# SyncE issues the far load of AW once the head load is in

## The chip, the cores and the metric

The kernel runs on the 8 cores of one Trainium2 chip. Each core does one eighth of the batch and none speaks to another. The metric is the device time in microseconds of the slowest core; it is given as a median of several runs.

## The reference

```python
# inputs_A, inputs_B: (512, 32, 64) f32, W: (32, 64, 64) f32
proj = jnp.einsum('bfe,fde->bfd', inputs_A, W)
p = proj[:, :, None, :] * inputs_B[:, None, :, :]
return p.reshape(512, 32 * 32, 64)
```

Each field f of A is projected by its own 64 x 64 matrix. The projected vector of every field is then multiplied, element by element, with every field of B. The output has 512 x 1024 x 64 floats, 134 MB in all and 16.78 MB on each core, against 1.57 MB of input on each core: the kernel writes over ten times what it reads.

## The kernel before, in words

A core has 64 rows of the batch. SBUF's 128 partitions hold the 64 rows twice: the lower half goes with the first 16 fields of B, the upper half with the other 16. The 32 fields of A are taken as 16 pairs; the two fields of a pair lie in the two halves of the contracted partitions.

**Loads.** SyncE issues four (L73 to L76), in this order and one behind the other: `head` (the first pair's A and W, and four fields of B, 192 KB), `b_rest` (the other twelve fields of B, 384 KB), `aw_near` (A and W of pairs 1 to 3, 192 KB) and `aw_far` (A and W of pairs 4 to 15, 768 KB). Each has its own semaphore. SyncE's last instruction (L77) waits for all stores.

**GpSimd** waits for `aw_far` and copies its A part twice side by side into `a_twice` (L90), so that one matmul per field fills all 128 rows of PSUM. Pairs 0 to 3 don't use this: they take two matmuls of 64 rows (L116).

**TensorE** works in four groups: pair 0 (waits for `head`), pairs 1 to 3 (wait for `aw_near`), pairs 4 to 7 (wait for the copy) and pairs 8 to 15. Each group has two PSUM banks of its own, and one semaphore `proj_ready` counts finished groups. The matmuls of the last two groups stand in L112.

**VectorE** multiplies (L129) in 17 pieces: pair 0 is cut into a piece over four fields of B (needs `head`) and one over twelve (needs `b_rest`); each further pair is one piece of 128 x 2048 products, 1,024 KB. A piece waits for nothing but its group of projections and, at the start, B. All products of a core have room in SBUF, so VectorE never waits for a store.

**ScalarE** issues the 17 stores (L84), each when its piece is ready. Stores thus go through ScalarE's DMA queue (q10 in the profile) and loads through SyncE's (q1).

Of the kernel before, what the change touches and what calls it, by code (L numbers as in the profile page):

```python
# [36 lines left out]
def projected_pairwise_products(nc, head, b_rest, aw_near, aw_far, out):  # L37
# [5 lines left out]
    with ExitStack() as ctx:  # L43
# [3 lines left out]
        def sem(name):  # L47
            return ctx.enter_context(nc.semaphore(name))
# [10 lines left out]
        head_loaded = sem("head_loaded")  # L59
# [10 lines left out]
        @block.sync  # L70
        def _(sp):
            in_head = AW + HEAD_G * E
            sp.dma_start(head_sb[:, 0:in_head], head[:, :]).then_inc(head_loaded, 16)  # L73
            sp.dma_start(head_sb[:, in_head:], b_rest[:, :]).then_inc(b_rest_loaded, 16)  # L74
            sp.dma_start(aw_sb[:, 0:NEAR, :], aw_near[:, :, :]).then_inc(aw_near_loaded, 16)
            sp.dma_start(aw_sb[:, NEAR:, :], aw_far[:, :, :]).then_inc(aw_far_loaded, 16)  # L76
            sp.wait_ge(stored, 16 * len(PIECES))  # L77

# [42 lines left out]
        @block.vector  # L121
        def _(dve):
            def multiply(n, q, k):
                _, g0, g1 = PIECES[n]
                a, z = SPANS[n]
                shape = [P, 2, g1 - g0, E]
                proj = ps_proj[:, q, :, k * E:(k + 1) * E].rearrange("p h (o e) -> p h o e", o=1)
                b = head_sb[:, AW + g0 * E:AW + g1 * E].rearrange("p (o g e) -> p o g e", o=1, e=E)
                nc.vector.tensor_tensor(  # L129
                    products[:, a:z].rearrange("p (h g e) -> p h g e", h=2, e=E),  # L130
                    proj.to_broadcast(shape), b.to_broadcast(shape),
                    ALU.mult).then_inc(products_ready, 1)

            n = 0
            for q, pairs in enumerate(GROUPS):
                dve.wait_ge(proj_ready, q + 1)
                for k, j in enumerate(pairs):
                    while n < len(PIECES) and PIECES[n][0] == j:
                        if n == 0:
                            dve.wait_ge(head_loaded, 16)  # L140
                        elif n == 1:
                            dve.wait_ge(b_rest_loaded, 16)
                        multiply(n, q, k)
                        n += 1
# [42 lines left out]
```

## Time and profile before

| | us |
|---|---|
| median of 3 runs | 59.03 (58.55 to 59.09) |
| the profiled execution | 59.03 |
| its longest span (core 3) | 57.2 |
| spans of the 8 cores | 56.5 to 57.2 |
| VectorE busy | 35.4 (62%) |
| TensorE busy | 6.8 (12%) |
| GpSimd busy | 1.7 (3%) |
| moved by DMA on the core | 18.35 MB, mean 321 GB/s |

The span runs from the first to the last instruction of a core; the time of a run has 1.8 us more around it. Busy times are sums over an engine's instructions and say nothing on when they lie. A time "to landing" of a DMA is counted from its issue until its semaphore is complete. TensorE's granted clock is 1.0 of full on all cores. All times in the text are counted from the start of the core's span, and where no core is named, it is core 3, the slowest.

### The profile page before, as it was taken

How to read it: one execution, taken by the hardware profiler on the slowest of the kernel's cores; microseconds unless marked ns; L12 is line 12 of the kernel's file. 1: busy time of each engine (PE TensorE's matmuls, PEld its weight loads, DVE VectorE, ACT ScalarE, POOL GpSimd, SP SyncE). 2: the span in 40 equal slices, each digit the busy share in tenths (PEclk: the TensorE clock that was granted, in tenths of full speed). 3: DMA queues.
4: the chain of work that ended last, by engine and by line, in shares of the span. 5: the costliest groups of instructions: out<-in, count | busy, mean ns of one | idle time of the engine just before them, and what ended most of it. 6: DMA issues, size and time to landing. Idle time of an engine off the chain costs nothing.

```text
span 57.2 us, 228 instructions; the slowest of 8 cores (56.5 to 57.2 us)
## 1 busy us (share of the span) xinstructions
PE 6.8 (12%) x80; PEld 6.2 (11%) x80; DVE 35.4 (62%) x17; POOL 1.7 (3%) x5
## 2 busy tenths in 40 slices
PE   0030410099960000000000000000000000000000
PEld 0020400099950000000000000000000000000000
DVE  0009679999999999999999999999300000000000
POOL 1000001800000000000000000000000000000000
DMA  0696799999999999999999999999999999999940
GB/s 0 164 291 113 235 312 428 448 402 384 367 355 344 355 367 349 349 355 361 355 332 361 361 361 349 355 338 349 349 344 361 344 361 361 338 344 361 361 155 11
DMA packets 3024, 18.35 MB, mean 321 GB/s; under 512 B 336, under 2 KB 592, under 8 KB 1104
## 3 DMA queue, kind: packets, MB, share of 16 engines
q10 hardware_dynamic: 2448, 16.78, 82.5%
q1 hardware_dynamic: 576, 1.57, 10.5%
HBM read 1.57 MB, written 16.78 MB: 321 GB/s over the span
## 4 chain that ended last, share of the span: by engine, by line
DVE 54%; DMA 8%; DVEq 4%; PE 2%; SPq 1%; issue 0%
DVE products_sb L129 54%; DMA aw_sb<-aw_near 8%; DVEq L43 4%; PE ps_proj L116 2%; SPq L74 1%; SPq L73 1%
## 5 line engine op out<-in xcount | busy, mean ns | idle before, releaser
L129 DVE TENSOR_TENSOR products_sb<-ps_proj,head_sb 128x2048 f32<-128x2048 f32 (+2 forms) x17 | 35.4, 2155 | 5.1 <-PE ps_proj L116 5.1
L112 PE MATMUL ps_proj<-aw_sb,a_twice 64*128 64x64 f32 x48 | 5.4, 420 | 3.9 <-POOL a_twice L90 3.9
L112 PEld LDWEIGHTS ps_proj<-aw_sb,a_twice 64*128 64x128 f32 x48 | 5.2, 328 | 4.1 <-POOL a_twice L90 4.1
L90 POOL COPY a_twice<-aw_sb 128x1536 f32<-128x1536 f32 x1 | 1.5, 1462 | 9.4 <-DMA aw_sb<-aw_far 9.4
L116 PE MATMUL ps_proj<-aw_sb 64*64 64x64 f32 x24 | 0.9, 320 | 2.2 <-DMA aw_sb<-aw_near 2.2
L116 PEld LDWEIGHTS ps_proj<-aw_sb 64*64 64x64 f32 x24 | 0.7, 216 | 2.4 <-DMA aw_sb<-aw_near 2.4
L116 PE MATMUL ps_proj<-head_sb 64*64 64x64 f32 x8 | 0.5, 339 | 3.8 <-DMA head_sb<-head 3.8
L116 PEld LDWEIGHTS ps_proj<-head_sb 64*64 64x64 f32 x8 | 0.3, 203 | 3.8 <-DMA head_sb<-head 3.8
L157 POOL MEMSET const-float32-0.0<- 128x1 f32 x1 | 0.1, 98 | 0.2 <-issue 0.2
L157 POOL MEMSET const-bfloat16-1.0<- 128x1 bf16 x1 | 0.1, 101 | 0.0
L157 POOL MEMSET const-uint8-127<- 128x1 uint8 x1 | 0.1, 101 | 0.0
L157 POOL MEMSET const-float32-1.0<- 128x1 f32 x1 | 0.1, 98 | 0.0
## 6 DMA issues: line engine op xcount, KB each, us to landing
products<-products_sb ACTq DMA_DIRECT2D x15, 1024.0 KB, 11.2
aw_sb<-aw_far SPq DMA_DIRECT2D x1, 768.0 KB, 7.7
products<-products_sb ACTq DMA_DIRECT2D x1, 768.0 KB, 5.9
head_sb<-b_rest SPq DMA_DIRECT2D x1, 384.0 KB, 3.7
products<-products_sb ACTq DMA_DIRECT2D x1, 256.0 KB, 5.6
head_sb<-head SPq DMA_DIRECT2D x1, 192.0 KB, 3.0
aw_sb<-aw_near SPq DMA_DIRECT2D x1, 192.0 KB, 4.8
```

The lines of the kernel that those rows point to most:

```text
L43: with ExitStack() as ctx:
L73: sp.dma_start(head_sb[:, 0:in_head], head[:, :]).then_inc(head_loaded, 16)
L74: sp.dma_start(head_sb[:, in_head:], b_rest[:, :]).then_inc(b_rest_loaded, 16)
L90: nc.gpsimd.tensor_copy(a_twice[:, :, :, :], once.to_broadcast([P, PAIRS - FAR, 2, ROWS])).then_inc(a_doubled, 1)
L112: last = nc.tensor.matmul(ps_proj[:, q, h, k * E:(k + 1) * E], both, w, start=True, stop=True)
L116: last = nc.tensor.matmul(ps_proj[half * ROWS:(half + 1) * ROWS, q, h, k * E:(k + 1) * E], a, w, start=True, stop=True)
L129: nc.vector.tensor_tensor(products[:, a:z].rearrange("p (h g e) -> p h g e", h=2, e=E), proj.to_broadcast(shape), b.to_broadcast(shape), A ...
L157: nc = bacc.Bacc("TRN2", target_bir_lowering=False, num_devices=CORES)
```

## The change

Ahead of the fourth load SyncE waits until the first has landed. Each load keeps its size, its place and its semaphore, and nothing else is changed.

```diff
             sp.dma_start(head_sb[:, 0:in_head], head[:, :]).then_inc(head_loaded, 16)
             sp.dma_start(head_sb[:, in_head:], b_rest[:, :]).then_inc(b_rest_loaded, 16)
             sp.dma_start(aw_sb[:, 0:NEAR, :], aw_near[:, :, :]).then_inc(aw_near_loaded, 16)
+
+            sp.wait_ge(head_loaded, 16)
             sp.dma_start(aw_sb[:, NEAR:, :], aw_far[:, :, :]).then_inc(aw_far_loaded, 16)
             sp.wait_ge(stored, 16 * len(PIECES))
```

## Rows read from the trace of the kernel before

**Rows 1.** Busy time by stage: stage and length, engines, granted clock, DMA share, GB/s.

```profile
1.00:2.00 1.00, 0.00 (x0) 0.00 (x0) 0.00 (x0) 0.00 (x0) 1.00 0.22 29
2.00:3.00 1.00, 0.00 (x0) 0.00 (x0) 0.00 (x0) 0.00 (x0) 1.00 0.86 263
3.00:4.00 1.00, 0.24 (x8) 0.24 (x8) 0.00 (x0) 0.00 (x0) 1.00 1.31 321
4.00:5.00 1.00, 0.26 (x8) 0.07 (x4) 0.68 (x2) 0.00 (x0) 1.00 0.84 83
5.00:6.00 1.00, 0.00 (x0) 0.00 (x0) 1.00 (x2) 0.00 (x0) 1.00 0.64 157
...
8.00:9.00 1.00, 0.00 (x0) 0.00 (x0) 1.00 (x1) 0.00 (x0) 1.00 0.98 383
...
16.00:54.00 38.00, 0.73 (x8) 0.54 (x6) 24.54 (x12) 0.00 (x0) 1.00 1.01 352
```

**Rows 2.** Three stores with their landings, one by one, and VectorE in order of time.

```profile
L84 ACTq DMA_DIRECT2D products<-products_sb x1: 338/338/338, 9.8 to 9.8; - x1
DMA to landing us min/median/max: 5.8/5.8/5.8
...
L84 ACTq DMA_DIRECT2D products<-products_sb x1: 339/339/339, 16.4 to 16.4; - x1
DMA to landing us min/median/max: 8.0/8.0/8.0
...
L84 ACTq DMA_DIRECT2D products<-products_sb x1: 338/338/338, 40.6 to 40.6; - x1
DMA to landing us min/median/max: 16.3/16.3/16.3
...
14.08 26.46 DVE L129 TENSOR_TENSOR products_sb<-ps_proj,head_sb 128x2048 f32<-128x2048 f32 x12
```

**Rows 3.** The page's chain that ended last, by line.

```profile
DVE products_sb L129 54%; DMA aw_sb<-aw_near 8%; DVEq L43 4%; PE ps_proj L116 2%; SPq L74 1%; SPq L73 1%
```

**Rows 4.** Order of time: start, us, engine, line, operation, count [idle before, releaser].

```profile
0.74 0.37 SPq L73 DMA_DIRECT2D head_sb<-head  x1
...
2.10 0.43 SPq L76 DMA_DIRECT2D aw_sb<-aw_far  x1
...
3.76 0.49 PE L116 MATMUL ps_proj<-head_sb 64*64 64x64 f32 x8 [3.76 <-DMA head_sb<-head]
...
5.05 13.88 ACTq L84 DMA_DIRECT2D products<-products_sb  x7
...
9.83 1.46 POOL L90 COPY a_twice<-aw_sb 128x1536 f32<-128x1536 f32 x1 [9.38 <-DMA aw_sb<-aw_far]
...
11.34 5.39 PE L112 MATMUL ps_proj<-aw_sb,a_twice 64*128 64x64 f32 x48 [3.93 <-POOL a_twice L90]
```

**Rows 5.** Core 4, order of time; core 0, stages; cores 1 and 6, chain.

```profile
4.14 0.49 PE L116 MATMUL ps_proj<-head_sb 64*64 64x64 f32 x8 [4.14 <-DMA head_sb<-head]
...
4.00:4.75 0.75, 0.22 (x8) 0.03 (x4) 0.46 (x1) 0.00 (x0) 1.00 0.00 0
...
1.62 5.91 DMA aw_sb<-aw_near
...
1.63 4.64 DMA aw_sb<-aw_near
```

**Rows 6.** Waits of SyncE's DMA queue: line, what it waited for, us, times, longest.

```profile
SPq L43 <- DMA products<-products_sb: 54.3, 1, 54.3
```

**Rows 7.** The page's DMA issues: count, KB each, us from issue to landing.

```profile
aw_sb<-aw_far SPq DMA_DIRECT2D x1, 768.0 KB, 7.7
...
products<-products_sb ACTq DMA_DIRECT2D x1, 256.0 KB, 5.6
...
aw_sb<-aw_near SPq DMA_DIRECT2D x1, 192.0 KB, 4.8
```

## The prediction, made before the change was run

> **What bounds the kernel now.** I read the DMA rate by stage first, then the stores' landings, then the first ten microseconds in order of time, and last the chain of waits.
>
> The rate by stage shows a full core from 16 to 54 us: DMA share 1.01 at 352 GB/s, while VectorE works only 24.5 of those 38 us [rows 1]. Sixteen of the 18.35 MB are stores. The stores' landings say the same: VectorE issues a piece every 2.2 us (twelve in 26.46 us), a piece is 1,049 KB, and at 352 GB/s it takes 2.98 us to write. So the backlog grows: the store issued at 9.8 lands after 5.8 us, the one at 16.4 after 8.0, the last, issued at 40.6, after 16.3, at 56.9 [rows 2]. That landing releases SyncE and is the end. The chain of waits names VectorE for 54% [rows 3], but it follows the last instruction's issue; VectorE is through at 40.5 and has room of many microseconds behind it. The time is therefore (bytes still to move) / 352 GB/s, plus whatever the DMA engines lose before they are full. Only two things can change it: lost or won DMA time before about 8 us, or a hole in the stores later, if VectorE starves longer than the backlog.
>
> Against the time: the profiled run took 59.03 us, the median of the three shown too; its longest span is 57.2, so 1.8 us lie around it and stay.
>
> **The change, part by part.** SyncE issues the far load at 2.10 us now; with the wait it issues it when the head load is in, which is when TensorE starts, 3.76 us [rows 4]. So the issue moves by 1.7 us, on core 4, where the head comes at 4.14, by 2.0 [rows 5]. The issue itself is one, before and after. Nothing else is queued behind it on SyncE but the wait for the stores, which lasts 54.3 us [rows 6]: cost nothing. The other three loads keep their places. ScalarE's and GpSimd's own queues hold only stores and the copy; neither instruction is touched.
>
> When could the far load's bytes move today? The SyncE queue carries head, b_rest, near and far in this order. The first three are 192 + 384 + 192 KiB = 786 KB. Summed from the rate by stage, the core has moved 29 + 263 + 321 + 83 = 696 KB by 5.0 us and 853 KB by 6.0 [rows 1]; 786 KB are passed at about 5.0 + 90/157 = 5.6 us. The near load, issued at 1.62, lands 4.8 us later at 6.4 [rows 7], some 0.8 after its last byte by this sum. So the far load, issued at 2.10, sits without moving until about 5.6 us, and lands at 9.8.
>
> When could they move after the change? The head load is issued at 0.74 and the core moves 29 KB in the second from 1.0 to 2.0, which at the 263 GB/s of the next second is the last 0.1 us of it: about 1.1 us from issue to first byte. So the far load is ready at 3.8 + 1.1 = 4.9 us, 0.7 us before its turn. On core 4 it is 5.2, and there too the near load comes late. The bound on the loss: if the engines don't keep step, some of what moved from 4 to 5 us (83 KB) was far's already; moved later it costs 83 / 352 = 0.24 us. The bound without any cover, if far had its turn at once and all of the shift counted, is 1.7 us. The nearest row is the sum of bytes, which says that there is cover, so I take 0.
>
> What could be won? From 4 to 6 us the core moves 240 KB in 2 us, which the 321 GB/s of the second before would do in 0.75: a hole of 1.25 us with loads outstanding. Core 0 shows it sharper: nothing at all from 4.00 to 4.75 us. If the pending far load made the hole, up to 1.25 us come back. But at 4.0 us the other three loads had 786 - 613 = 173 KB open themselves, and by the sum far had moved nothing. I take 0.
>
> **Is there room if the far load lands later?** The copy starts with it at 9.83 and takes 1.46; TensorE starts at 11.34 and does 48 matmul records in 5.39 us, so the 16 of the next four pairs are done at 13.14 [rows 4]. VectorE wants them at 14.08 [rows 2]: 0.94 us to spare. After that VectorE waits, but the stores have a backlog: the store at 16.4 lands after 8.0 us and the one at 9.8, with little ahead of it, after 5.8, so 2.2 us more. Together the far load may land 3.1 us later before the end moves; the largest delay of its issue is 2.0. The wait that the change may put on VectorE (up to 1.7 - 0.94 = 0.8 us) costs nothing at the end. If that cover were gone, 0.8 us would be the price.
>
> The rule against the change stands in the Trainium skill, DMA: Bandwidth & Descriptors, Rules for kernel authors: to overlap a DMA with compute, issue it early, so that its fixed cost is hidden. By that rule the late issue shows in full, as in the second rival. The sum above keeps it hidden behind the near load.
>
> Sum: 59.03 + 0 (SyncE) + 0 (0 to 0.24, uneven engines) - 0 (hole) = 59.0 us.
>
> **Rivals.** A difference under 1%, 0.6 us, is about what a measurement of this kernel can tell from no change; the three runs of before span 58.55 to 59.09.
>
> *Faster, the reads are relieved.* With far's reads out of the way, b_rest and near land sooner and the stores begin sooner. For it: the hole from 4 to 6 us; DMA share 1.31 in the second from 3 to 4, more than one packet open per engine [rows 1]; and near takes from issue 5.91 us on core 1 but 4.64 on core 6 [rows 5], so it can be 1.3 us quicker. Against it: far has not moved by then, and every core writes at the same 352 GB/s afterwards. 59.03 - 1.25 = 57.8 at most; half of it gives 58.4.
>
> *Slower, the stores queue behind a later far load.* The 256 KB store is issued at 5.05 and lands 5.6 us later at 10.65, after far's 9.8 though it is small [rows 4, 7]: it seems to have waited for far. If far's bytes start later, so do all stores, and what the engines idle is lost one for one. It decides where far's first byte comes after 5.6 us, that is, where issue to first byte is over 1.8 us instead of 1.1; the change is slower by over 1% from 2.4 us on. Up to 59.03 + 1.7 = 60.7; the likelier part of it is 59.7 to 60.2.
>
> *Slower, far comes behind the stores and VectorE starves.* The 256 and 768 KB stores (1,049 KB) take 2.7 us at 383 GB/s, the rate from 8 to 9 us. With the 1.7 of the later issue the far load lands 4.4 us later, 1.3 beyond the room: 60.3. Against it: today the small store lands after far, and it would still be issued 1.25 us behind it. The Trainium skill, DMA: Bandwidth & Descriptors, Queues, rings and completion order, says that each DMA engine takes turns between the queues that have work, which would let the stores in; the order of landings here doesn't show such turns.
>
> *The wait does nothing*, because the head is in by then: excluded, since SyncE is free for the far load at 2.10 us and the head is in at 3.76 [rows 4].
>
> **How the numbers follow.** Forecast, within 1% (its own range 58.5 to 59.5): 0.75. Reads relieved, over 1% faster: 0.13. Stores behind a late far load, over 1%: 0.10. VectorE starved: 0.02. The range 58.4 to 59.6 holds the 0.75 and the near edges of the faster and the slower case, some 0.06 more; the far ends, 57.8 and 60.7, stay out.
>
> **What would show it.** Far's issue at about 3.8 us in the order of time; near still landing near 6.4 (sooner: the relief is real); far landing at 9.8 to 10.3 (beyond 11.5: the second rival; beyond 13: the third); the small store landing at about 10.6; VectorE's stretch from 7.5 us on without a break of over 0.8; 352 GB/s after 16 us; the last store landing 16.3 us after its issue, or less by just what VectorE lost. The forecast is wrong if the DMA rate from 5 to 8 us is lower by more than 200 KB in sum, or higher by as much.

## The result, and the profile after

The changed kernel takes 59.70 us (median of 22 runs, 59.13 to 60.11), the kernel before 58.92 (22 runs, 58.44 to 59.36). The ratio is 1.0119, 95% interval 1.0092 to 1.0145: slower by 1.2%, 0.7 us. The forecast was no change, 59.0 us with a range of 58.4 to 59.6. The profiled run took 59.40 us. Ratios, here and below, leave out a run that lies over 1.5% above the fastest of its kernel; medians keep it.

The slowest core's first fourteen microseconds after, in order of time (start, us, engine, line, operation, count [idle before, releaser]); they answer to [rows 4]:

```profile
1.63 0.42 SPq L75 DMA_DIRECT2D aw_sb<-aw_near  x1
3.90 0.33 SPq L78 DMA_DIRECT2D aw_sb<-aw_far  x1
3.93 0.49 PE L118 MATMUL ps_proj<-head_sb 64*64 64x64 f32 x8 [3.93 <-DMA head_sb<-head]
...
5.21 13.54 ACTq L86 DMA_DIRECT2D products<-products_sb  x7
...
10.36 1.46 POOL L92 COPY a_twice<-aw_sb 128x1536 f32<-128x1536 f32 x1 [9.91 <-DMA aw_sb<-aw_far]
...
11.87 5.39 PE L114 MATMUL ps_proj<-aw_sb,a_twice 64*128 64x64 f32 x48 [4.91 <-POOL a_twice L92]
13.89 6.69 DVE L131 TENSOR_TENSOR products_sb<-ps_proj,head_sb 128x2048 f32<-128x2048 f32 x3 [0.17 <-PE ps_proj L114]
```

The far load is issued at 3.90 and its copy starts at 10.36, half a microsecond later than before. VectorE stands for 0.17 us at pair 4, and on this core alone.

The page's DMA issues after (KB each, us from issue to landing), beside [rows 7]:

```profile
aw_sb<-aw_far SPq DMA_DIRECT2D x1, 768.0 KB, 6.4
...
products<-products_sb ACTq DMA_DIRECT2D x1, 256.0 KB, 5.8
...
aw_sb<-aw_near SPq DMA_DIRECT2D x1, 192.0 KB, 4.4
```

The late issue makes far's own flight shorter, 6.4 us for 7.7, but not by all of its 1.8 us. The small store, issued at 5.2, lands at 11.0, still after far (10.3).

Now the stages after, to be read against [rows 1] (stage and length, engines, clock, DMA share, GB/s):

```profile
5.00:6.00 1.00, 0.00 (x0) 0.00 (x0) 1.00 (x2) 0.00 (x0) 1.00 0.77 89
6.00:7.00 1.00, 0.92 (x24) 0.73 (x24) 0.84 (x1) 0.00 (x0) 1.00 0.87 215
...
16.00:54.00 38.00, 1.26 (x12) 1.07 (x11) 24.36 (x12) 0.00 (x0) 1.00 1.01 352
```

From 16 us on nothing has changed: 352 GB/s. The loss is made before. One core's profile scatters, so I take all eight cores and the stage from 5 to 7 us. First the kernel before, in a second profile of it (experiment e9, its eight cores in order):

```profile
5.00:7.00 2.00, 0.40 (x16) 0.40 (x20) 1.53 (x1) 0.00 (x0) 1.00 0.93 260
5.00:7.00 2.00, 0.00 (x0) 0.00 (x0) 0.79 (x1) 0.00 (x0) 1.00 0.98 287
5.00:7.00 2.00, 0.51 (x20) 0.51 (x23) 1.22 (x1) 0.00 (x0) 1.00 0.77 233
5.00:7.00 2.00, 0.00 (x0) 0.00 (x0) 1.06 (x1) 0.00 (x0) 1.00 0.92 233
5.00:7.00 2.00, 0.69 (x24) 0.69 (x24) 1.27 (x1) 0.00 (x0) 1.00 1.08 287
5.00:7.00 2.00, 0.00 (x0) 0.00 (x0) 1.25 (x1) 0.00 (x0) 1.00 0.94 243
5.00:7.00 2.00, 0.00 (x0) 0.00 (x0) 1.07 (x1) 0.00 (x0) 1.00 1.07 263
5.00:7.00 2.00, 0.00 (x0) 0.00 (x0) 1.53 (x1) 0.00 (x0) 1.00 0.86 232
```

and the changed kernel:

```profile
5.00:7.00 2.00, 0.00 (x0) 0.00 (x0) 1.58 (x1) 0.00 (x0) 1.00 0.72 157
5.00:7.00 2.00, 0.08 (x4) 0.08 (x8) 0.59 (x1) 0.00 (x0) 1.00 0.91 234
5.00:7.00 2.00, 0.92 (x24) 0.73 (x24) 1.84 (x2) 0.00 (x0) 1.00 0.82 152
5.00:7.00 2.00, 0.87 (x24) 0.73 (x24) 1.23 (x2) 0.00 (x0) 1.00 0.93 141
5.00:7.00 2.00, 0.00 (x0) 0.00 (x0) 1.01 (x1) 0.00 (x0) 1.00 0.87 167
5.00:7.00 2.00, 0.00 (x0) 0.00 (x0) 0.98 (x1) 0.00 (x0) 1.00 0.53 147
5.00:7.00 2.00, 0.27 (x9) 0.28 (x12) 1.37 (x1) 0.00 (x0) 1.00 1.02 164
5.00:7.00 2.00, 0.00 (x0) 0.00 (x0) 1.05 (x1) 0.00 (x0) 1.00 0.71 195
```

The last two columns carry the case. The mean rate falls from 255 to 170 GB/s. The share falls less, from 0.94 to 0.81. It adds up how long the packets that start in the stage are open, over the time of sixteen engines; a packet that runs on past the stage counts in full where it starts, so a share can pass 1. Rate over share is then the rate at which the sixteen engines move bytes while they have a packet open: 270 GB/s before, 208 after. So part of the loss is engines without a packet, but the larger part is packets that are open longer.

Which packets these are can be told by their size, since a packet of far has 6,144 bytes and one of near 1,536. Summed over the eight cores and the same stage, far's packets move 258 and 268 GB/s over their own share in the two profiles of before and 167 and 188 in the two of the changed kernel. Near's are as quick as they were (277 and 269 against 287 and 303). The slow ones are far's first: its first sixteen packets on a core are open for 603 and 583 ns in the mean before and for 897 and 780 ns after. Its last sixteen take 234 ns in all four. Its very first packet starts at about the same time, at 4.9 and 4.5 us before and at 4.9 in both profiles after.

The next table has the means of the stage for every kernel whose far load is issued by about 4 us, with the KB that the average core has moved by 8 us, and with how much later than before the average core ends in the timed runs of the same session.

| kernel (profile) | far issued, us | share 5 to 7 | GB/s 5 to 7 | GB/s over share | KB by 8 us | cores' mean, us over before | ratio of times |
|---|---|---|---|---|---|---|---|
| before | 2.10 | 0.88 | 238 | 271 | 1408 | | 1 |
| before (e9) | 2.10 | 0.94 | 255 | 270 | 1499 | | |
| fixed delay (e10) | 2.57 | 0.88 | 220 | 249 | 1409 | 0.19 | 1.001 |
| fixed delay (e11) | 3.53 | 0.85 | 184 | 215 | 1365 | 0.49 | 1.0104 |
| changed | 3.2 to 3.9 | 0.81 | 170 | 208 | 1325 | | 1.0119 |
| changed (e1) | 3.2 to 3.6 | 0.92 | 201 | 218 | 1387 | 0.46 | 1.0091 |
| 64 KB early (e5) | 2.10 / 3.4 | 0.90 | 196 | 218 | 1405 | 0.22 | 1.0055 |
| 256 KB early (e4) | 2.10 / 3.6 | 0.86 | 221 | 257 | 1478 | 0.09 | 1.0029 |

The share scatters from profile to profile (0.81 and 0.92 for the same kernel), and so do the bytes by 8 us (1,408 and 1,499). The mean of rate over share scatters less (271 and 270, 208 and 218), though single cores of the changed kernel lie anywhere from 152 to 275, and it goes with the time, but for e5.

### The profile page after: what moved, and what is told of

Read it like the earlier page. It is cut to its first block, busy times and chain, and to the rows that moved or that the text cites. A ratio compares the mean times of both kernels' runs of the same rounds, so it can differ in the third digit from the quotient of the medians.

```text
span 57.6 us, 228 instructions; the slowest of 8 cores (56.4 to 57.6 us)
## 1 busy us (share of the span) xinstructions
PE 6.8 (12%) x80; PEld 6.2 (11%) x80; DVE 35.5 (62%) x17; POOL 1.7 (3%) x5
## 3 DMA queue, kind: packets, MB, share of 16 engines
q1 hardware_dynamic: 576, 1.57, 10.3%
## 4 chain that ended last, share of the span: by engine, by line
DVE 42%; issue 17%; DVEq 4%; PE 3%; POOLq 3%
DVE products_sb L131 42%; DVEq L43 4%; PE ps_proj L114 3%; POOLq L43 3%; POOLq L159 0%
```

## The experiments

Four theories were put to the test. **A**: the DMA engines run out of work before far's data can start. **B**: the wait makes the cores uneven, and only the slowest is later. **C**: the first packets of a load are slow, and an early issue hides this under the load ahead of it. **D**: some of a core's sixteen engines fall behind the others.

**e1, the changed kernel again.**

> The changed kernel itself, to have it beside the variants and more profiles of it. Theory A (the DMA engines run dry before the far load's data starts, and every core loses that time): the mean over the eight cores' spans is 0.4 to 0.8 us above that of the kernel before, like the slowest. Theory B (the cores get less even: some wait longer for the head than others, and the memory that they share serves the early ones first): the mean over the cores moves by under 0.25 us and the slowest core by 0.6 to 0.8. Theory C (the first packets of the far load are slow to start, and this start was covered by the near load): the data moved by 8 us on a core is 80 to 250 KB less than before, and far lands 0.3 to 0.6 us later. Ratio about 1.012 for all.

59.47 us against 58.99 (ratio 1.0091, 1.0056 to 1.0127). The mean over the cores' spans in the timed runs is 57.15 us against 56.69, the slowest core 57.68 against 57.17. In the runs of the result the changed kernel's mean is 57.03. So the average core is later, by 0.35 to 0.46 us (in e1 each core number by 0.29 to 0.63), and the slowest by 0.5 to 0.6. B is not the main thing. By 8 us the average core has moved 1,325 and 1,387 KB in its two profiles.

**e2, far after b_rest; e3, far after near.**

```diff
-            sp.wait_ge(head_loaded, 16)
+            sp.wait_ge(b_rest_loaded, 16)       # e2
+            sp.wait_ge(aw_near_loaded, 16)      # e3
```

> The far load is issued when b_rest has landed, about 5 to 6 us, instead of when the head has (3.7). Theory A and C: every further 1 us of issue costs nearly 1 us on every core, since far has had its turn by 5.6: 60.7 to 61.3 us, ratio 1.03 to 1.04. Theory B alone: the loss stays near 0.7 us, ratio 1.01 to 1.02, as the spread between the cores grows little. If the backlog of stores covered late loads, it would be 59.0 to 59.7.

> The far load is issued when the near load has landed, about 6.3 to 7.5 us. Theory A and C: stores now get in ahead of it, the engines are dry from about 5.6 until the small store's data; 61 to 62.5 us, ratio 1.035 to 1.06, and VectorE waits for the far pairs for 1 to 2 us. Theory B alone: ratio 1.01 to 1.02.

60.93 us (1.0286, 1.0235 to 1.0337) and 61.32 (1.0405, 1.036 to 1.0451). Lateness costs more the more there is of it. e2 came below the 1.03 expected of A and C and above B. Here the small store gets ahead of far and VectorE waits, as the third rival of the prediction has it; e2, slowest core:

```profile
12.90 1.46 POOL L92 COPY a_twice<-aw_sb 128x1536 f32<-128x1536 f32 x1 [12.46 <-DMA aw_sb<-aw_far]
...
16.44 4.49 DVE L131 TENSOR_TENSOR products_sb<-ps_proj,head_sb 128x2048 f32<-128x2048 f32 x2 [2.12 <-PE ps_proj L114]
```

The far load, issued at 5.96, lands 6.9 us later, and VectorE stands for 2.1 us at pair 4. No DMA time is lost by it, because the stores issued before keep the engines full in the meantime:

```profile
14.00:15.00 1.00, 0.58 (x6) 0.58 (x6) 0.32 (x1) 0.37 (x1) 1.00 1.04 440
15.00:16.00 1.00, 1.00 (x14) 1.00 (x12) 0.00 (x0) 0.00 (x0) 1.00 1.01 393
```

In e3 VectorE stands for 1.7 to 2.7 us, and the mean share is 1.00 or more in each microsecond from 11 to 18 us too. The loss of both lies before 11 us. The stages of e3 on its slowest core, far issued at 6.00, show the slow start of a read load in the open:

```profile
7.00:8.00 1.00, 0.00 (x0) 0.00 (x0) 1.00 (x2) 0.00 (x0) 1.00 0.89 43
8.00:9.00 1.00, 0.00 (x0) 0.00 (x0) 1.00 (x1) 0.00 (x0) 1.00 0.16 18
9.00:10.00 1.00, 0.00 (x0) 0.00 (x0) 1.00 (x2) 0.00 (x0) 1.00 0.86 123
10.00:11.00 1.00, 0.00 (x0) 0.00 (x0) 1.00 (x1) 0.00 (x0) 1.00 0.91 307
```

The packets behind these lines: eight of far's start between 7.0 and 7.3 us, and each stays open for 1.6 to 2.2 us; the ninth starts at 8.6. So half of the sixteen engines hold a packet that hardly moves, and the other half have none. No byte of this core's stores moves from 7 to 10 us: the small store is through by 6.5, and the next one's first packet starts at 11.2, behind far. The average core of e3 moves 95, 141 and 175 GB/s from 7 to 10 us.

**e4, 256 KB of far at once; e5, 64 KB at once.** The rest is issued once the head is in; the copy waits for both.

```diff
+            sp.dma_start(aw_sb[:, NEAR:NEAR + 4, :], aw_far[:, :, :]).then_inc(aw_far_loaded, 16)
             sp.wait_ge(head_loaded, 16)
-            sp.dma_start(aw_sb[:, NEAR:, :], aw_far[:, :, :]).then_inc(aw_far_loaded, 16)
+            sp.dma_start(aw_sb[:, NEAR + 4:, :], aw_far2[:, :, :]).then_inc(aw_far2_loaded, 16)
```

> The far load is split: pairs 4 to 7 (256 KB) are issued at once as in the kernel before, pairs 8 to 15 (512 KB) after the head is in; the copy waits for both. One more load of SyncE. Theory A: the first part keeps the engines in work until 5.6 + 0.8 us, so the loss is gone: 58.9 to 59.1, ratio 0.998 to 1.003. Theory B: SyncE's late issue is as uneven as in the changed kernel, so ratio 1.008 to 1.012. Theory C: if each load has a slow start of its own, the second one's is covered by the first one's data, ratio 1.000 to 1.004.

> As the split kernel, but only pair 4 (64 KB, 512 bytes a partition) is issued at once, and the other eleven pairs (704 KB) after the head is in. Theory A (engines dry until far's data can start): 64 KB cover some 0.2 us, and the runs so far put the loss at 0.35 us in the mean over the cores, so half or more of it is gone: mean of the cores 56.7 to 56.9 against 57.1, ratio 1.001 to 1.006. Theory C (each load starts slowly and needs data of another load beside it to cover about 1 us of start): 64 KB don't cover it, and the ratio stays at 1.008 to 1.012.

256 KB early: 59.03 us against 58.99 (1.0029, 1.0003 to 1.0055); mean over the cores 56.79 against 56.69. The wait for the head, its jitter and all, is still there, and about three quarters of the loss are gone. The first sixteen packets of the late part (4,096 bytes each) are open for 314 ns here, by the byte as much as 471 ns for far's whole-size packets: behind 256 KB of far they start faster than far itself does in either kernel. 64 KB early: 59.23 against 58.83 (1.0055, 1.0023 to 1.0086), mean 56.86 against 56.63: half of it. B falls with this. The half of 64 KB is what A expected; it does not exclude C, whose 1.008 was too high.

**e6, 256 KB at once and the rest after b_rest; e13, the same with two copies**, the first of pairs 4 to 7 alone.

```diff
-            sp.wait_ge(head_loaded, 16)
+            sp.wait_ge(b_rest_loaded, 16)
...
+            pool.wait_ge(aw_far_loaded, 16)     # e13
+            double(0, 4)
+            pool.wait_ge(aw_far2_loaded, 16)
+            double(4, PAIRS - FAR)
```

> Pairs 4 to 7 (256 KB) at once, pairs 8 to 15 (512 KB) once b_rest has landed (about 5.5 us) instead of the head. The whole far load issued then costs 2.9%. If what counts is only that the engines have load data to move until the late load starts (A, C), the 256 KB carry them from 5.6 to about 6.6, where the late load's first data come in: most of the 2.9% is gone, ratio 1.002 to 1.012. If the lateness itself costs, through VectorE's wait for the copy or through the stores that get ahead, the ratio stays at 1.02 or above.

> As the kernel with pairs 4 to 7 at once and pairs 8 to 15 after b_rest (ratio 1.0268), but GpSimd copies in two parts, the first as soon as pairs 4 to 7 are in, so that TensorE and VectorE don't wait for the late part at pair 4. If the cost there is VectorE's wait (the copy began at 11.3 and VectorE stood for 0.3 to 0.5 us on two cores), the ratio falls to 1.010 or below. If it is DMA time lost by the late part itself (stores get in ahead of it and it starts slowly), nothing changes: ratio 1.02 to 1.03.

60.42 us against 58.83 (1.0268, 1.0232 to 1.0304), the second of the two outcomes named: with 256 KB ahead, the late part still costs nearly what the whole late load costs in e2. Two copies: 60.15 against 58.84 (1.0177, 1.0124 to 1.0231). The slowest core gains about a third of the loss by the second copy (the ratio is that of four runs), but the average core gains nothing: it is 0.88 us later than before in both. In the profile of e6 VectorE stands at pair 4 on two cores alone, for 0.34 and 0.47 us, while the mean share is 1.00 or more from 12 us on. That VectorE's wait cost the third is therefore not shown. At least two thirds stay with the late part. The stores are there by then: the late part of e6 is issued at 4.4 to 5.9 us over the cores, the small store at about 5, so the part has stores beside it or ahead of it. How the rest divides was not settled.

**e7, a touch of far's rows; e8, stores held back.** Both start from e3.

```diff
+            sp.dma_start(touch[:, :, :], aw_far[:, 0:1, 0:16]).then_inc(touched, 16)   # e7
...
+            act.wait_ge(aw_far_loaded, 16)                                             # e8
             for n, (a, z) in enumerate(SPANS):
```

> As the kernel that issues far once near has landed (ratio 1.0405), with one small load more right behind near: 64 bytes of every row of far (8 KB) into a tile of its own, issued at 2.1 us. In that kernel's profile the far load is slow to start: 1 to 2.3 us for first packets, 95 to 175 GB/s from 7 to 10 us. If the start is slow because the rows are touched for the first time, the touch makes it quick: the rate from 7 to 10 us over 250 GB/s and the ratio 1.02 to 1.03. If it is slow because all engines of all cores start reading long rows at once, nothing changes: ratio 1.037 to 1.045.

> As the kernel that issues far once near has landed, but ScalarE issues no store before the far load has landed, so the far load has the DMA engines for itself. The time is not the point (it should be 1 to 3 us above 61.3), the far load's is. If the stores beside it make its start slow, it now takes 1.0 + 786 KB / 352 + 0.9 = 4.1 us from issue to landing instead of 6.4, and moves at 300 GB/s or more from its second microsecond. If the start is slow by itself, it takes 5 us or more, with under 200 GB/s in the first 1.5 us of its data.

The touch changes nothing: 61.58 us, 1.0433 (1.0379 to 1.0488). Rows read for the first time are not the reason. With the stores held (62.19 us, one run), far lands 4.9 us after its issue instead of the 6.7 of e3's slowest core (4.1 to 5.3 over the cores instead of 5.9 to 6.9). Its stages on the slowest core, issued at 6.28:

```profile
7.00:8.00 1.00, 0.22 (x10) 0.03 (x4) 1.00 (x2) 0.00 (x0) 1.00 0.83 154
8.00:9.00 1.00, 0.00 (x0) 0.00 (x0) 1.00 (x1) 0.00 (x0) 1.00 0.82 276
9.00:10.00 1.00, 0.00 (x0) 0.00 (x0) 1.00 (x2) 0.00 (x0) 1.00 0.69 289
```

The answer lies between the two expected. Alone, a load's first microsecond of data moves 154 / 0.83 = 186 GB/s over share and the next 337: a slow start is there without any store. Far's first sixteen packets are open for 521 ns in the mean over the cores, about as in the kernel before, and for 1,084 ns in e3, right behind the small store. So with a small store just ahead it is twice as long; why, the runs do not show.

**e9, the kernel before again.**

> The kernel before itself, for a second profile of it, as one profile showed cores at 57.0 us in the mean where the timed runs have 56.65. If the late far load costs DMA time in the first 8 us (A, C), a typical profile of before has moved 60 to 150 KB more by 8 us than the two of the changed kernel (1,325 and 1,387 KB), and its slowest of the sixteen engines is done 0.3 to 0.5 us earlier on the average core. If it costs by making the engines of a core uneven (D), the mean over the engines of the last store is the same in both and only the last engine comes later.

One run, 58.59 us. The cores' mean is 56.4 us where the first profile had 57.0; the timed runs stand between, at 56.69. It has moved 1,499 KB by 8 us, 112 to 174 more than the changed kernel. The mean of both profiles of before is 1,453 KB, of the changed kernel 1,356; 97 KB at 352 GB/s would be 0.28 us of the 0.35 to 0.46 that the average core loses. But the lead doesn't last. From 10 to 12 us this profile of before has a hole of its own, with a mean share of 0.81 at 335 GB/s (the first profile 0.94 and 389, the changed kernel 0.90 and 378, 0.94 and 393), and by 54 us before is ahead by 39 KB alone (17,918 and 18,040 KB against 17,925 and 17,955), 0.11 us.

What is left shows at the end, and there theory D has its sign. Each of the sixteen engines ends its part of the last store with a small packet. Over the eight cores these come at 55.37 and 54.98 us in the mean before and at 55.34 and 55.23 in the changed kernel, nearly the same. The last of the sixteen comes 0.73 and 0.52 us behind this mean before, 0.51 in e10, but 0.68 and 0.90 in the changed kernel, 0.86 in e11 and 1.1 to 1.2 in e6 and e13. With two profiles a side and this scatter D is not proven, but it is not excluded either, and it may be the larger part of how the slow start reaches the time.

**e10 and e11, a fixed delay.** SyncE waits for a memset on GpSimd, which is otherwise idle then, and not for the head.

```diff
-            sp.wait_ge(head_loaded, 16)
+            sp.wait_ge(late, 1)
...
+            nc.gpsimd.memset(idle[:, :], 0.0).then_inc(late, 1)   # 128x2048 in e10, 128x3200 in e11
```

> SyncE waits for a memset of 128x2048 on GpSimd ahead of the far load instead of for the head: a delay that is the same on all cores. From the copy (1536 columns in 1.46 us, begun at 0.4) the issue comes at about 2.4 us, or earlier if memsets are quicker, so 0.3 us or less late. Theory A, C and D: the far load is ready by 3.5 us, before any engine is through with the near load (4.2 at the earliest), so nothing is lost: ratio 0.998 to 1.002. If the two loads' landing on each other at the same engines in the first microseconds counts, it is above 1.003.

> The same with 128x3200: issue at about 3.4 to 3.5 us on all cores, about as late as in the changed kernel (3.2 to 3.9), but even and not tied to the head. Theory B (the unevenness between cores costs): ratio 1.000 to 1.005, with the cores as even as before. Theories A, C, D (lateness costs, whatever it is that SyncE waits for): ratio 1.006 to 1.012, mean over the cores 0.25 to 0.45 us above before.

The order of time of e10 and of e11:

```profile
0.74 1.80 POOL L93 MEMSET idle<- 128x2048 f32 x1 [0.29 <-POOLq L163]
...
2.57 0.33 SPq L81 DMA_DIRECT2D aw_sb<-aw_far  x1
```

```profile
0.74 2.76 POOL L93 MEMSET idle<- 128x3200 f32 x1 [0.29 <-POOLq L163]
...
3.53 0.33 SPq L81 DMA_DIRECT2D aw_sb<-aw_far  x1
```

Issued at 2.57 us the far load costs nothing that the time shows: 58.98 against 58.89 (1.001, 0.9979 to 1.004). The average core is already 0.19 us later, and far's first sixteen packets are open for 722 ns, between the 590 of before and the 840 of the changed kernel. Issued at 3.53 on every core it costs all: 59.46 against 58.89 (1.0104, 1.0048 to 1.016), the average core 0.49 us later, the first packets 808 ns. So it does not matter what SyncE waits for; it matters when it issues. The cost grows with the delay, and the slowest core shows it somewhere between 2.57 and 3.53 us. This ends B.

**e12, far issued by ScalarE at its start**, as a version that might beat both.

```diff
-            sp.dma_start(aw_sb[:, NEAR:, :], aw_far[:, :, :]).then_inc(aw_far_loaded, 16)
...
+            act.dma_start(aw_sb[:, NEAR:, :], aw_far[:, :, :]).then_inc(aw_far_loaded, 16)
             for n, (a, z) in enumerate(SPANS):
```

> From the kernel before, the far load is issued by ScalarE at its start (about 0.7 us) instead of by SyncE at 2.10, on the queue of the stores. If only lateness beyond some 2.6 us costs (A, C), earlier wins nothing by itself: ratio 0.997 to 1.003. If the far load slows the b_rest and near loads by running beside them instead of behind, near lands 1 us or more later and VectorE's first long pieces with it: ratio 1.003 to 1.015. If all reads side by side hide more of their slow starts, the core has moved over 1,600 KB by 8 us (1,408 and 1,499 in the two profiles of before) and the ratio is 0.99 to 0.997.

60.80 us against 58.84 (1.0332, 1.0294 to 1.037), worse than each expectation. The slowest core, in order of time:

```profile
0.74 0.40 ACTq L80 DMA_DIRECT2D aw_sb<-aw_far  x1
0.74 0.37 SPq L73 DMA_DIRECT2D head_sb<-head  x1
...
7.65 0.49 PE L116 MATMUL ps_proj<-head_sb 64*64 64x64 f32 x8 [7.65 <-DMA head_sb<-head]
8.15 1.46 POOL L90 COPY a_twice<-aw_sb 128x1536 f32<-128x1536 f32 x1 [7.70 <-DMA aw_sb<-aw_far]
```

The head, a quarter of far's size and issued at the same time on the other queue, is in at 7.65 us instead of 3.8 (5.05 to 7.65 over the cores), half a microsecond ahead of far. The reads as such go well (1,558 KB by 8 us on the average core, nearly all of them loads), but there is nothing to store: 144 and 66 GB/s on the average core in the ninth and tenth microseconds. No version tried beats the kernel before.

## Why the prediction was wrong

**The bound.** Right in the main. The rate of about 352 GB/s after 16 us and the stores as the end hold in every profile. The early microseconds are not the only place where DMA time is lost or won: from 10 to 12 us the share is 0.81 in one profile of before, and how far the last engine lags the others at the end differs by some 0.3 us from kernel to kernel.

**SyncE, and what is queued behind it.** Right: the issue at 3.90 us, nothing else moved.

**"Far is ready at 4.9 us, 0.7 us before its turn", cost 0.** This step failed: the term put at 0 measured 0.7 us. It summed a core's bytes into one moment for the turn, and took a load that is ready for one that runs. Two things were missing. The turn is not one moment: in the kernel before, far's first packet starts at 4.4 to 5.8 us over the cores (4.5 on core 3, where the prediction had it still until 5.6) and its sixteenth at 5.3 to 6.5. And a load's first packets are slow, the slower the later it is issued (590 ns for 2.10 us, 722 for 2.57, 780 to 897 for 3.2 to 3.9). Issued at 2.57 us or earlier, the core moves 249 to 271 GB/s over share from 5 to 7 us, at 3.2 to 3.9 us 208 to 218. Splitting the stage's loss by these factors: at before's 270, the changed kernels' mean share (0.87 over both) would have moved 235 GB/s against 246 of before, and did move 185. So about 11 of the 61 GB/s lost are idle engines (A) and about 50 slow packets (C). Counted moment by moment, packets are open on 0.91 and 0.96 of the engines before and on 0.86 and 0.89 after, which makes the idle part 16. This splits the rate of one stage, not the 0.7 us: how much of the time comes by the bytes and how much by engines that fall behind the others (D) is open.

**The bound of that step, 0.24 us.** Wrong with it. The average core loses 0.35 to 0.46 us. What the bound was for is small: of the 83 KB moved from 4 to 5 us 18 were far's on core 3, 10 on the average core, which is 0.05 us or less. The loss came another way, which had no term. The other end, 1.7 us, was left to a rival; had both ends held the range, the forecast would have been slower.

**The hole from 4 to 6 us, gain 0.** Right for this change, although far had begun to move by then on most cores: the near load lands 4.4 us after its issue on the slowest core, within what single cores showed before [rows 5, 7].

**VectorE's room.** Right. The 0.94 us to spare were used up, VectorE stood for 0.17 us, and that on one core. The room of 3.1 us held as well: in e2 and e3 far lands up to 3 us later than before and VectorE stands for up to 2.7 us, with the DMA engines full all the while. What e13 wins over e6 is on the slowest core alone and may have another cause.

**The signs.** Most of those named came true: far's issue at 3.90, its landing at 10.3, no break of VectorE over 0.8 us, and 105 KB less from 5 to 8 us on the average core where 200 were allowed. They were too coarse for a change of 0.7 us: 200 KB at 352 GB/s are 0.57 us, nearly all of it. Two missed by little: the small store lands at 11.0, not 10.6, and the last store 16.8 us after its issue, not 16.3.

**The rivals.** The one that happened is the second, the stores behind a later far load, given 0.10. Its sign and its place hold: the small store again lands after far, and its first packet starts at 8.25 and 8.10 us instead of 8.03 and 7.87. Its condition does not: it asked for a first byte later than 5.6 us, and far's first packet starts at 4.9 us on the average core, before and after; what came late was speed. That its price, 59.7 to 60.2 as the likelier part, just holds the measured 59.70 is therefore luck. The relief of the reads didn't show. The share of 1.31 given for it comes mostly of packets that run on past the stage: at no moment from 3 to 4 us are more than 18 open on a core of that profile.

**Against the Trainium skill.** e12 shows the head kept back by a far load that was issued at the same time on the other queue. The Trainium skill, DMA: Bandwidth & Descriptors, Queues, rings and completion order, says that a DMA engine drains a whole packet of many descriptors from one queue before it takes the next. The trace agrees as far as it goes: 128 rows over sixteen engines are eight each; about half of the head's 128 packets on the slowest core start by 4 us, the rest only later, in part close to the end of far's. The Trainium skill, DMA: Bandwidth & Descriptors, Rules for kernel authors, asks for an early issue. The runs agree and give the price: nothing in the time for 0.5 us of delay, 0.9 to 1.2% for 1.1 to 1.8 us.

**What stays open.** Why the first packets of a load are slow, and slower when it is issued late: not for want of an earlier touch (e7), not only for the stores (e8). How the slow start becomes time: the bytes by 54 us hold 0.11 us of the average core's loss, the lag of the last engine seems to hold more of it, and the slowest core loses up to 0.3 us beyond the average. How the cost of a late part behind 256 KB (e13, 1.0177) divides between its slow start and the stores ahead of it.

## What to carry to other kernels

A DMA that "doesn't move before x anyway" still wants its issue well ahead of x. Here far's first packets start at 4.5 to 4.9 us and most of its bytes after 5.6; an issue at 3.53 us was too late, and at 2.57 the slowest core showed no loss while the average core showed 0.19 us. When you delay an issue, don't set the cover to 1 or 0 from the core's mean bytes; divide the rate by the DMA share in the stage, and a low quotient shows packets that are open and hardly move. Take it over all cores, as a single one scatters. If a late load can't be avoided, send a part of it early: 256 of 768 KB gave three quarters back where the rest followed by 4 us (e4), and little where it followed at 4.4 to 5.9 us (e6).

## What I had not expected of the hardware

A load that starts on idle engines moves 43, 18 and 123 GB/s in its first three microseconds right behind a small store (e3, slowest core) and 154 GB/s in its first one alone (e8), against 289 to 307 two or three microseconds on. A packet of 6 KB that takes 234 ns later in the load took up to 2.2 us at its start.

A small load issued together with a large one on another queue came in half a microsecond ahead of the large one, at 7.65 us instead of 3.8 (e12).

The end of a core is not sharp. The changed kernel's slowest core in its last three microseconds:

```profile
54.00:55.00 1.00, 0.00 (x0) 0.00 (x0) 0.00 (x0) 0.00 (x0) 1.00 0.75 262
55.00:56.00 1.00, 0.00 (x0) 0.00 (x0) 0.00 (x0) 0.00 (x0) 1.00 0.30 123
56.00:57.00 1.00, 0.00 (x0) 0.00 (x0) 0.00 (x0) 0.00 (x0) 1.00 0.04 16
```

From 54 us on fewer and fewer engines have work, at no lower a rate each (349, 410 and 400 GB/s over the share); the last one sets the time, 2.5 us after the first is through (0.7 to 2.1 on the other cores).
